# Linear attention on one core: low products by G in the two row halves of PE's array, and some statistics of x on ACT

### What is the reference?

```python
def attn(x, wq, wk, wv, wo):             # x: 8 x 4096 x 512, D = 64
    Q, K, V = x @ wq.T, x @ wk.T, x @ wv.T
    energy = einsum('bnd,bne->bde', K, V)
    context = einsum('bnd,bde->bne', Q, energy) * sqrt(3.0 / D)
    return context @ wo.T

x = x + attn(layernorm(x), wq, wk, wv, wo)
x = x + ffn(layernorm(x), gate_w, experts)   # 8 experts, each takes n/8 rows after 8 Sinkhorn steps
```

### What does the change do?

Two things are done. In the steps that have both a projection and an attention product, except the first step of a batch that makes G, the product by G's high part stays as it is, and the product by G's rest uses 64 rows only: tile 0 of the pair in rows 0 to 63 of the array, tile 1 in rows 64 to 127, one directly after the other, after both high products. For that, tile 1's q is laid out as rest and then high part (ACT makes one more copy of 64 columns in every projection step). The product of q's rest by G's rest is left out in these steps. There are 104 such steps. The order of DVE and ACT in them is changed too. Second, the statistics of the second tile of every third pair after pair 18 (36 tiles) are taken by ACT: a pass that sums x, two one-column operations, and a pass that sums the squares of the deviations.

```diff
+        def one_row(s, i, m):
+            n = 2 * (3 * i + m) + (i == 1 and m == 2)
+            return qkv[:, s % 2, n:n + 2].rearrange("p a d -> p (a d)")
+        def in_halves(s):
+            return s < NPAIR and s >= LAG and s % PB != 1
+        def second_by_act(q):
+            return q > LAG and q % 3 == 2
...
# POOL, normalise(q)
-                pool.wait_ge(s_mv, 2 * q + 2)
+                pool.wait_ge(s_mv, dve_tiles(q + 1))
+                if second_by_act(q):
+                    pool.wait_ge(s_xv, act_tiles(q + 1))
...
# ACT
+            def x_sum(q):
+                n = act_tiles(q)
+                act.wait_ge(s_ld[q % 4], (q // 4 + 1) * 16)
+                if n > 0:
+                    act.wait_ge(s_xv, n)
+                nc.scalar.activation(act_junk, xr[:, q % RING, 1], ACT.Copy, accum_out=sum_x[:, :]).then_inc(s_xs, 1)
+            def x_mean(q):
+                act.wait_ge(s_xs, act_tiles(q) + 1)
+                nc.scalar.activation(mvx[:, 2 * q + 1, 0:1], sum_x[:, :], ACT.Copy, scale=1.0 / E)
+                nc.scalar.activation(shift_x[:, :], sum_x[:, :], ACT.Copy, scale=-E ** -1.5).then_inc(s_xm, 1)
+            def x_variance(q):
+                act.wait_ge(s_xm, act_tiles(q) + 1)
+                nc.scalar.activation(act_junk, xr[:, q % RING, 1], ACT.Square, bias=shift_x[:, :], scale=E ** -0.5,
+                                     accum_out=mvx[:, 2 * q + 1, 1:2]).then_inc(s_xv, 1)
             def qkv_high(s):
...
+                nc.scalar.activation(qkv[:, s % 2, 4 * 3], p_qkv[s % 2][:, QKV0 + 5 * D:QKV0 + 6 * D],
                                      ACT.Copy, scale=SQ / (SY * SW))
...
                     high(s + 1, 0)
-                if a2:
+                if in_halves(s - 1):
+                    square(m - 1, 1)
+                if s + 3 < NPAIR and second_by_act(s + 3):
+                    x_sum(s + 3)
+                if a2 and not in_halves(s):
                     square(m, 0)
                 if a1:
                     qkv_high(s)
                 logits(s, a1, a2)
+                if s + 3 < NPAIR and second_by_act(s + 3):
+                    x_mean(s + 3)
...
                 if a2:
-                    square(m, 1)
+                    square(m, 0 if in_halves(s) else 1)
+                if s + 3 < NPAIR and second_by_act(s + 3):
+                    x_variance(s + 3)
...
# DVE
             def x_stats(q, i):
+                if i == 1 and second_by_act(q):
+                    return
...
+                if in_halves(s):
+                    if s + 1 < NPAIR:
+                        rest(s + 1, 0)
+                    if s + 3 < NPAIR:
+                        x_stats(s + 3, 0)
+                    add(m, 0)
+                    qkv_rest(s)
+                    if s + 1 < NPAIR:
+                        rest(s + 1, 1)
+                    add(m, 1)
+                    if s + 3 < NPAIR:
+                        x_stats(s + 3, 1)
+                        x_moments(s + 3)
+                    continue
...
# PE
+            def attend_high(m, i):
+                if m > 0:
+                    pe.wait_ge(s_x1, 2 * m + i - 1)
+                nc.tensor.matmul(p_out[i][:, :], qT[:, m % RING, i], g_hi[:, m // PB % 2, 0:E], start=True, stop=False)
+            def attend_low(m):
+                for i in range(2):
+                    r = slice(i * D, (i + 1) * D)
+                    nc.tensor.matmul(p_out[i][:, :], qT[r, m % RING, i], g_lo[r, m // PB % 2, 0:E],
+                                     start=False, stop=True).then_inc(s_o, 1)
...
-                    if a2:
+                    if in_halves(s):
+                        attend_high(m, i)
+                        if i == 1:
+                            attend_low(m)
+                    elif a2:
                         attend(m, i)
                     if s + 1 < NPAIR:
                         transpose(s + 1, i)
```

More of the change, by code:

```diff
@@ L86, in linear_attention_moe_kernel @@
         y_lo = y_w[:, GT * E // 2:].bitcast(F16).rearrange("p (i e) -> p i e", i=GT)
-        qkv = sb("qkv", [P, 2, 2, 3, 2, D], F16)
+        qkv = sb("qkv", [P, 2, 4 * 3 + 1, D], F16)
         w_hi = sb("w_hi", [P, CH, NC + X], F16)
@@ L220, in linear_attention_moe_kernel @@
         idx_s = sb("idx_s", [P, GT], I32)
+        act_junk = win_list[:, 0:E // P].rearrange("p b l -> p (b l)")
+        sum_x = sb("sum_x", [P, 1], F32)
+        shift_x = sb("shift_x", [P, 1], F32)
         x_v = x.rearrange("b (p g t) e -> b g p t e", p=P, t=2)
@@ L234, in linear_attention_moe_kernel @@
         s_mv = sem("x_moments_done")
+        s_xs = sem("x_summed_by_act")
+        s_xm = sem("x_mean_by_act")
+        s_xv = sem("x_variance_by_act")
         s_pool = sem("pool_chain")
@@ L325, in linear_attention_moe_kernel, with high_and_low @@
                    slice(h * BX // 2, (h + 1) * BX // 2)) for h in range(2)]
+        def high_and_low(s):
+            u = qkv[:, s % 2, 0:4 * 3].rearrange("p (n a) d -> p n a d", a=2)
+            return u[:, :, 0, :], u[:, :, 1, :]
+        def one_row(s, i, m):
[3 more added lines that the diff above has]
+            return s < NPAIR and s >= LAG and s % PB != 1
         def step(r, i, h):
@@ L342, in logits_out, with act_tiles, dve_tiles @@
             return lgp[:, LAG + m:LAG + m + n, f:f + X]
+        def second_by_act(q):
+            return q > LAG and q % 3 == 2
+        def act_tiles(q):
+            return sum(second_by_act(n) for n in range(q))
+        def dve_tiles(q, i=0):
+            return 2 * q + i - act_tiles(q)
         def by_tile(a):
@@ L357, in _ @@
         def _(sp):
-            for m, w in enumerate((wq, wk, wv)):
+            for m, w in enumerate((wk, wv, wq)):
                 sp.dma_start(wall[:, m], w).then_inc(s_w, 16)
@@ L375, in _ @@
                 if q >= 4:
-                    sp.wait_ge(s_bn, 2 * (q - 4) + 2)
+                    sp.wait_ge(s_bn, dve_tiles(q - 3))
                 load(q)
@@ L384, in _ @@
                         sp.wait_ge(s_sq, 2 * m)
-                        sp.wait_ge(s_bn, 2 * (m - 1 + RING - 4) + 2)
+                        sp.wait_ge(s_bn, dve_tiles(m - 1 + RING - 3))
                         load(m - 1 + RING)
@@ L647, in square @@
                                      accum_out=ssq1[:, k:k + 1]).then_inc(s_sq, 1)
+            def x_sum(q):
[12 more added lines that the diff above has]
+                                     accum_out=mvx[:, 2 * q + 1, 1:2]).then_inc(s_xv, 1)
             def qkv_high(s):
                 act.wait_ge(s_qkv, s + 1)
-                nc.scalar.activation(qkv[:, s % 2, :, :, 0, :].rearrange("p t m d -> p (t m) d"),
+                nc.scalar.activation(high_and_low(s)[0],
                                      p_qkv[s % 2][:, QKV0:QKV0 + 6 * D].rearrange("p (m d) -> p m d", m=6),
+                                     ACT.Copy, scale=SQ / (SY * SW))
+                nc.scalar.activation(qkv[:, s % 2, 4 * 3], p_qkv[s % 2][:, QKV0 + 5 * D:QKV0 + 6 * D],
                                      ACT.Copy, scale=SQ / (SY * SW))
@@ L854, in x_stats @@
             def x_stats(q, i):
-                k = 2 * q + i
+                if i == 1 and second_by_act(q):
+                    return
                 if i == 0:
@@ L860, in x_moments @@
             def x_moments(q):
-                for i in range(2):
-                    dve.wait_ge(s_bn, 2 * q + i + 1)
+                for i in range(1 if second_by_act(q) else 2):
+                    dve.wait_ge(s_bn, dve_tiles(q, i + 1))
                     nc.vector.bn_aggr(mvx[:, 2 * q + i], stats[:, q % 2, i]).then_inc(s_mv, 1)
@@ L871, in qkv_rest @@
                 dve.wait_ge(s_lg, s + 1)
-                nc.vector.scalar_tensor_tensor(qkv[:, s % 2, :, :, 1, :].rearrange("p t m d -> p (t m) d"),
+                nc.vector.scalar_tensor_tensor(high_and_low(s)[1],
                                                p_qkv[s % 2][:, QKV0:QKV0 + 6 * D].rearrange("p (m d) -> p m d", m=6),
-                                               SQ / (SY * SW), qkv[:, s % 2, :, :, 0, :].rearrange("p t m d -> p (t m) d"),
+                                               SQ / (SY * SW), high_and_low(s)[0],
                                                ALU.mult, ALU.subtract).then_inc(s_ql, 1)
@@ L1378, in energy_and_qT @@
                 for i in range(2):
-                    ins = nc.tensor.transpose(p_qT16[:, i * P:(i + 1) * P], qkv[:, q % 2, i, 0].rearrange("p a d -> p (a d)"),
-                                              ident16[:, :])
+                    ins = nc.tensor.transpose(p_qT16[:, i * P:(i + 1) * P], one_row(q, i, 2), ident16[:, :])
                 ins.then_inc(s_qt, 1)
@@ L1384, in energy_and_qT @@
                 for i in range(2):
-                    ins = nc.tensor.matmul(p_en[:, 0:P], qkv[:, q % 2, i, 2].rearrange("p a d -> p (a d)"),
-                                           qkv[:, q % 2, i, 1].rearrange("p a d -> p (a d)"), start=first and i == 0,
```

(1 more changed line is left out.)

### Where does the old version spend its time?

The page is one execution under the profiler, slowest core; times in us unless marked ns, Lnnn a source line. Parts: engine busy times, 40 slices in busy tenths (PEclk is TensorE's granted clock), DMA queues, the critical chain, the costliest instruction groups (busy, mean ns, idle before and its releaser), DMA issues.

```text
span 1148.2 us, 26217 instructions
## 1 busy us (share of the span) xinstructions
PE 966.7 (84%) x7780; PEld 706.1 (61%) x7781; DVE 978.8 (85%) x2167; ACT 727.1 (63%) x1832; POOL 757.8 (66%) x1257
## 2 busy tenths in 40 slices
PE   7999999999999999999857742232689999999994
PEld 6988888888888888888623321112545555555552
DVE  5999999999999999999877777788867777777773
ACT  3557777777777777777774355514656565656552
POOL 7876679798787987879659950000056666676664
PEclk9999999999999999999987775566979999999998
DMA  5546767677676777767483100000045555455541
GB/s 183 154 136 232 251 227 251 229 242 255 229 250 229 249 240 238 245 233 245 191 328 130 62 1 0 0 0 0 10 138 169 166 168 165 161 172 169 169 147 41
DMA packets 59323, 192.44 MB, mean 168 GB/s; under 512 B 10462, under 2 KB 10462, under 8 KB 59232
## 3 DMA queue, kind: packets, MB, share of 16 engines
q1 hardware_dynamic: 42912, 143.30, 37.3%
q0 software_dynamic: 16320, 47.98, 12.8%
HBM read 103.43 MB, written 93.32 MB: 171 GB/s over the span
## 4 chain that ended last, share of the span: by engine, by line
DVE 45%; PE 25%; issue 12%; POOL 11%; ACT 4%; POOLq 1%; DMA 1%; SPq 0%; DVEq 0%; ACTq 0%
DVE y_pair L868 10%; DVE stats L858 10%; DVE big L879 10%; DVE qkv L872 4%; POOL big L583 3%; POOL qT L548 2%; POOL qT L539 2%; PE bank L1531 2%; PE q_banks L1554 2%; PE q_banks L1553 2%; PE q_banks L1555 2%; PE bank L1555 2%; PE bank L1554 2%; PE bank L1553 2%; DVE mvx L863 2%
## 5 line engine op out<-in xcount | busy, mean ns | idle before, releaser
L1334 PE MATMUL q_banks<-w_hi,y_pair 128*128 128x200 f16 x1024 | 257.6, 252 | 4.6 <-DVE g_lo L892 4.0
L1335 PE MATMUL q_banks<-w_lo,y_pair 128*128 128x200 f16 x1024 | 257.5, 251 | 0.0
L1336 PE MATMUL q_banks<-w_hi,y_pair 128*128 128x200 f16 x1024 | 257.4, 251 | 0.0
L583 POOL DMA_INDIRECT big<-out_dram,idx_g x104 | 106.6, 1025 | 174.8 <-ACT idx_g L780 141.8
L646 ACT ACTIVATE squares<-big,mvx 128x512 f16<-128x512 f32 x256 | 186.1, 728 | 51.9 <-DVE big L879 51.5
L427 POOL TENSOR_SCALAR y<-big,nm,rs 128x512 f32<-128x512 f32 x256 | 194.7, 768 | 14.0
L639 ACT ACTIVATE y_pair<-bank 128x512 f16<-128x512 f32 x256 | 152.8, 597 | 78.7 <-PE bank L1320 78.7
L868 DVE TENSOR_TENSOR y_pair<-bank,y_pair 128x512 f16<-128x512 f32 x256 | 174.4, 681 | 9.8 <-ACT y_pair L639 9.7
L858 DVE BATCH_NORM_STATS2 stats<-big 128x6 f32<-128x512 f32 x256 | 174.4, 682 | 0.0
L1320 PE MATMUL bank<-ident,y 128*128 128x128 f32 x1024 | 156.5, 276 | 2.2 <-POOL y L427 1.3
L1320 PEld LDWEIGHTS bank<-ident,y 128*128 128x128 f32 x1024 | 122.7, 141 | 55.7 <-POOL y L427 19.9
(11 more groups left out here) (289 smaller groups left out, 2467.3 us busy)
## 6 DMA issues: line engine op xcount, KB each, us to landing
big<-in_L_attn_x_dram SPq DMA_DIRECT2D x128, 512.0 KB, 4.4
out_dram<-big SPq DMA_DIRECT2D x128, 512.0 KB, 2.9
big<-in_L_ffn_experts_dram SPq DMA_DIRECT2D x8, 1024.0 KB, 5.3
big<-out_dram,idx_g POOLq DMA_INDIRECT x104, 3.4
out_dram<-big,idx_s POOLq DMA_INDIRECT x100, 2.8
big<-in_L_attn_wo_dram SPq DMA_DIRECT2D x2, 128.0 KB, 2.7
big<-in_L_attn_wq_dram SPq DMA_DIRECT2D x1, 128.0 KB, 2.6
big<-in_L_attn_wk_dram SPq DMA_DIRECT2D x1, 128.0 KB, 2.8
```

Source lines behind the costliest of these rows:

```text
L583: pool.indirect_dma_start(xg[:, j], None, rows, bass.IndirectOffsetOnAxis(ap=idx_g[:, j:j + 1], axis=0), bounds_check=B * N - 1, oob_is_er ...
L1334: nc.tensor.matmul(o, y_hi[:, k % 4, f], w_hi[:, c, w], start=c == 0, stop=False)
L1335: nc.tensor.matmul(o, y_hi[:, k % 4, f], w_lo[:, c, w], start=False, stop=False)
L1336: ins = nc.tensor.matmul(o, y_lo[:, k % 4, f], w_hi[:, c, w], start=False, stop=c == CH - 1)
```

### How fast was the old version?

| what | value |
|---|---|
| median of 3 runs | 1152.0 us |
| profiled execution, its time and its span | 1149.96 us, 1148.2 us |
| PE busy | 966.7 us (84%) |
| DVE busy | 978.8 us (85%) |
| POOL busy | 757.8 us (66%) |
| ACT busy | 727.1 us (63%) |

### What happened to the run time?

Run time went up by 0.79%.

The kernel takes 1159.9 us after the change (median of 4 runs, 1159.07 to 1161.56) and 1151.4 us before (4 runs beside it): a ratio of 1.0079, 95% interval 1.0067 to 1.0092. It is 8.5 us slower, where 13 us of gain were forecast.

A forecast was written before the change was run, and what follows sets the result against it. DVE and PE were taken as full at about 4.26 us a step; relief to 4.03 us would give about 23 us, but with POOL and ACT 4.13 us was assumed: 0.13 us times 104 is 13 us, so 1139 us, range 1127 to 1153.

The forecast's parts named there:

- The step on PE: Matmuls of the attention phase: PE loses one 0.22 us slot in each of 104 steps, about 23 us, if low products run together.
- strongest counter-case: In 36 loaded steps DVE waits for ACT 0.4 us more than the 0.7 us spared: adds about 14 us, 1166 us.
- DVE's relief: Attention phase: DVE loses the statistics of 36 tiles, about 0.7 us each, 25 us in all or 0.23 us a step.
- the 4.03 us of the prediction: Attention phase: both full engines, DVE and PE, come down from about 4.26 us to some 4.03 us a step.
- These steps shrink little: Steps with router work: PE already waits for POOL's y, 0.44 us in one shown, and nothing is taken from POOL.
- ACT's 3.3 us a step growing to about 3.8 us: ACT's mean step with the added passes and copy fits under 4.03 us; a step with both passes needs nearly 5 us.

### Why was the prediction wrong?

The prediction said: DVE and PE are both full at about 4.26 us a step, each is spared some 23 us, about 13 us of that come through, 1139 us. Measured were 1159.9 us against 1151.4 us.

**The main cause is a thing that the prediction passed over: the order of DVE's and ACT's lists that the halves call for.** The low products of a pair run together at the end of the step, so both additions come late, and DVE takes the last statistics of x one addition later. With this order, every product in full rows at its old place and every statistic on DVE, the kernel took 1160.6 us against 1151.5 us: all of the loss. With the halves on top it took 1160.7 us. The new layout of q and ACT's extra copy stayed in both, and that they cost nothing is read from the steps that stay at 4.24 us, not shown by a run of its own.

**About half of that loss goes through POOL.** In the kernel before, DVE's last aggregation of a step starts 1.20 us after its second rest of y (321.25 to 322.45 us in the trace), after the change 1.80 us (327.05 to 328.85 us). POOL, which turns the moments into y, gets them 0.60 us later. First the kernel before, then the one after:

```profile
321.25 0.68 DVE L868 TENSOR_TENSOR y_pair<-bank,y_pair 128x512 f16<-128x512 f32 x1
...
322.45 0.30 DVE L863 BATCH_NORM_AGGREGATE mvx<-stats 128x2 f32<-128x6 f32 x2
```

```profile
327.05 0.68 DVE L934 TENSOR_TENSOR y_pair<-bank,y_pair 128x512 f16<-128x512 f32 x1
...
328.85 0.30 DVE L929 BATCH_NORM_AGGREGATE mvx<-stats 128x2 f32<-128x6 f32 x2
```

In the steps in which POOL also works for the router it needs longer than DVE's 4.24 us, as its timeline shows (halves, all statistics on DVE):

```profile
243.86 0.19 POOL L455 TENSOR_SCALAR vpx<-mvx 128x2 f32<-128x2 f32 x1
...
246.92 1.17 POOL L526 TENSOR_TENSOR r<-var_p,mhalf 128x5 f32<-128x5 f32 x1
248.18 0.19 POOL L455 TENSOR_SCALAR vpx<-mvx 128x2 f32<-128x2 f32 x1
```

That is 4.32 us from one vpx, POOL's first instruction of a step, to the next, and 4.3 to 4.5 us in the neighbours. In the kernel before POOL was as slow in such a step, 4.31 us:

```profile
323.65 0.19 POOL L420 TENSOR_SCALAR vpx<-mvx 128x2 f32<-128x2 f32 x1
...
327.96 0.19 POOL L420 TENSOR_SCALAR vpx<-mvx 128x2 f32<-128x2 f32 x1
```

But there it lived on its lead: DVE kept its 4.24 us, and only in some batches was the last of these steps longer, 4.30 us at most. With 0.6 us less of lead these steps take POOL's time: 4.44, 4.31, 4.32, 4.31, 4.32 and 4.46 us in the batch from step 48 on. Two runs show the path. The kernel before, with nothing but the second tile's statistics and the moments moved behind one more addition, took 1157.1 us against 1151.6 us. And with POOL's inverse square roots of the router left out on both sides, the new order with the halves cost 4.8 us (1155.5, the median of runs from 1154.5 to 1159.1 us, against 1150.7 us) and not 9.6 us. Part of the 5.5 us of the moved moments isn't POOL's router work: the step after the one that makes G also grew, from 5.28 to 5.61 us in each of 6 batches, 2 us in all.

**The other half is not taken apart by a run of its own.** The traces show two places. Around each step that makes G, two steps together take 11.20 us and not 10.82 us, since the next step's list now begins with a rest of y that is not yet there (DVE waits 0.63 us for ACT; before, an addition stood first and it waited 0.28 us): 0.38 us in each of 6 batches, 2.3 us. And x is loaded later, since a load follows the store of a sum: its statistics begin 5.37 us after its issue (264.39 to 269.76 us, with the halves and all statistics on DVE) and not 6.74 us (321.34 to 328.08 us before), while a load takes 4.4 us in the middle and up to 6.6 us; single steps of 4.4 to 4.8 us with a load on the chain of waits appear in the new order without the roots.

**The step on PE was mis-sized.** The prediction took one slot of 0.22 us out of every step, 23 us in all, if the two low products ran side by side. They do run side by side, but the four products of a pair take 0.85 us in place of 0.86 us, and the transposes behind them take 0.05 us more; PE's shortest step is 4.18 us, and was 4.14 us. So the term is worth nothing, or a little less. What the sum left out is the price of changing from full rows to half rows and back. The waits of the kernel after show it (first 700 us; what waited, us in total, times, longest):

```profile
PEld q_banks L1451 <- issue: 24.2, 104, 0.2
PEld bank L1400 <- issue: 23.9, 105, 0.3
```

The 64-row load starts 0.23 us after PE's weight loads fell idle, and the full-row load of the next transpose again 0.23 us; a product then starts 0.31 us after the one ahead of it, and the next 0.32 us later, not 0.22 us. Full-row loads did better: before, the load for a low product starts at 323.16 us, with the high product that uses the same rows. By the Trainium skill ("TensorE: Matmul & The Clock Gate", section "The mechanism") PE pulls a weight load ahead of running matmuls when it goes to a row group that doesn't conflict with them, or to the background weight buffer. For the halves the trace agrees: the loads of the two halves start together (96.50 us), and neither was pulled ahead of the full-row product. The full-row load at 323.16 us would then have gone to that buffer, which the trace doesn't show. Nor does it tell whether the 0.1 us at each change is the load itself, 0.09 to 0.10 us long and no longer hidden, or PE running empty.

**DVE was spared, but ACT's passes took most of it back, and PE and POOL stood right behind.** The 36 statistics did leave DVE, and DVE's idle time ahead of the rest of y grew by 29 us (9.7 to 38.4 us). The prediction named this as its strongest counter-case: DVE, in order, waits for ACT's high part behind the second pass. It came about, smaller than priced: 0.79 us of wait for 0.7 us spared, a loaded step of 4.47 us of which DVE worked 3.68 us. Without the passes the kernel took 1155.3 us, with them 1159.9 us, and with all statistics on DVE 1160.7 us. So moving the statistics was worth 0.8 us at most on top of the new order, which is within the spread of these runs (1159.1 to 1161.6 and 1159.3 to 1162.9 us); without the new order, but with the new layout and copy, it lost 3.1 us (1154.3 us). Even without the passes DVE's relief gave no more than 5.4 us, and the trace of that run shows what stands right behind DVE: away from the router work three steps take 12.54 us (272.36 to 284.90 us), 4.18 us each, PE's shortest step, and with router work 12.94 us (250.64 to 263.58 us), 4.31 us each, POOL's time. DVE still waited 22.9 us for ACT's high parts there (80 to 550 us; 28.9 us with the passes), and single loads of x were late. So with PE's list not shortened, the step could come down from 4.24 us to 4.18 us at best, and not to the 4.03 us of the prediction.

**POOL was seen, but only as a limit to the gain.** "These steps shrink little" was the reading of PE's wait of 0.44 us. In fact POOL had no room left there, so anything that delays its input makes these steps longer. And ACT's 3.3 us a step growing to about 3.8 us was right as a mean (61.41 us busy of 70 at 4.3 us a step), and told nothing of the loaded step.

### What carries over to other kernels?

When a change moves an instruction in an in-order list, ask first what the instructions behind it feed, and how much lead that consumer has left; here 0.6 us of lead on an engine that was busy 59.6 of 70 us was worth about half of a loss of 9.6 us. What an engine is spared counts only down to the next one's list, here from 4.24 to 4.18 us a step. A mean load that fits says little when the added work stands in one step, directly ahead of what the full engine waits for. Before counting on half-array products inside a stream of full-row ones, price the change to half rows and back: here it cost all of the slot that the pair saves.

### What did the runs show of the hardware?

Two products of 64 rows with 512 columns started in the same 10 ns and took one slot, but changing from full rows to half rows and back cost about 0.1 us each time (0.31 and 0.32 us against 0.22 us). A store of 512 KB that was issued 0.4 us behind a load of 512 KB took 5.0 us to land, and 2.9 us where it was issued ahead of the load (medians of 128).
